# Four fused attention layers: media attention by halves of the head pairs with zero-padded queries, and three f16 products in place of f32 ones in layer 1 and in the media keys and values

## The edit

The q/k/v weights of layer 1 and the key/value weights of both media layers are split into f16 high and low parts (14 more chunks of 512 columns; the highs on ScalarE, the lows on VectorE for layer 1 and layer 2, on GpSimd for layer 3), as are the context, the normed x of layer 1 and the cross queries and keys. Their matmuls become three f16 products. In media attention, half c now holds head pairs 4c to 4c+3 with both heads of each, where it held one head of all eight pairs; the query tile gets a second slot per pair, and each slot is zero in the other head's 64 rows, so that scores contract over 128 rows. The evacuation of q is split between ScalarE (rows 0 to 63) and VectorE (rows 64 to 127), and VectorE clears the padding once a tile (`m_pad`). Weights of layer 3 are loaded as their places come free, not after the last `down`. The orders of all engines, the bank uses and the fillers are new.

```diff
 def l1_qk(g, part):
-    pe.wait_ge(s_w1[1], 16)
-    mm(ps[:, 0:D], [(y_all[g][:, i, k, :], w(i, k)) for i in range(2) for k in range(KD)])
+    pe.wait_ge(s_split[4], QKV_CHUNKS)
+    mm3(ps[:, 0:D], [([yq16[g][:, l, i, k, :] for l in range(2)], split_weight(4, at(i, k), D))
+                     for i in range(2) for k in range(KD)])
...
-def l1_cs(g, c):
+def l1_cs(g):                      # both halves in one call
+    for n, (l, m) in enumerate(((0, 1), (0, 0), (1, 0))):
+        for b in range(NB):
+            for c in range(NC):
+                own = of_sequence(c)
+                nc.tensor.matmul(ps[c][of_sequence(b), :], qc16[g][own, l, of_sequence(b)],
+                                 Kc[g][own, m, b].rearrange("p h s -> p (h s)"), start=n == 0, stop=n == 2)
...
 def m_k(n, g, c):
-    pe.wait_ge(s_wm[n - 2][0], 16)
+    context(g)
+    pe.wait_ge(s_kv[n], KV_CHUNKS // 2)
     for i in range(4):
-        last = mm(ps[:, i * P:(i + 1) * P], [(WKV[n][:, f:f + P], cT[g])])
+        last = mm3(ps[:, i * P:(i + 1) * P], [(kv_weight(n, f, P), [c16[g][:, l, :] for l in range(2)])])
...
 def m_s(n, g, c):
-    for i in range(NC):
-        read(pe, f"k{i}.{n}", g)
-        read(pe, f"q{i}.{n}", g)
+    read(pe, f"k{c}.{n}", g)
+    read(pe, f"q{c}.{n}", g)
+    pe.wait_ge(s1[g]["pad"], 1)
-    own = of_sequence(c)
-    for r in range(PR):
-        for b in range(NB):
-            nc.tensor.matmul(ps[of_sequence(b), r * S:(r + 1) * S], Q[g][own, r, of_sequence(b)], KMt[n][g][own, r, b, :], ...)
+    for j in range(NJ):
+        r = c * NJ + j
+        for a in range(2):
+            at = (2 * j + a) * S
+            for b in range(NB):
+                nc.tensor.matmul(ps[of_sequence(b), at:at + S], Q[g][:, r, a, of_sequence(b)], KMt[n][g][:, r, b, :], ...)
...
 def m_pv(n, g, c):
-    for i in range(NC):
-        read(pe, f"v{i}.{n}", g)
-        read(pe, f"t{i}.{n}", g)
+    read(pe, f"v{c}.{n}", g)
+    read(pe, f"t{c}.{n}", g)
...
 # ScalarE
+def kv_high(n, i):
+    act.wait_ge(s_wm[n - 2][0], 16)
+    copy(kv_parts(n, i)[0], WKV[n][:, i * CHUNK:(i + 1) * CHUNK]).then_inc(s_kv_high[n], 1)
 def m_q(n, g, c):
-    nc.scalar.activation(Q[g][:, c * NJ:(c + 1) * NJ, :], ps[:], ACT.Copy, scale=HDM ** -0.5)
+    nc.scalar.activation(Q[g][of_sequence(0), c * NJ:(c + 1) * NJ, 0, :], ps[of_sequence(0), :], ACT.Copy, scale=HDM ** -0.5)
...
 # VectorE
+def kv_low(n, i):
+    nc.vector.tensor_tensor(low, WKV[n][:, i * CHUNK:(i + 1) * CHUNK], high, ALU.subtract).then_inc(s_kv[n], 1)
+def m_pad(g):
+    dve.wait_ge(filled[n], v)        # the last "down" of the tile
+    for a in range(2):
+        last = clear(Q[g][of_sequence(a), :, 1 - a, :])
+def m_q(n, g, c):
+    nc.vector.tensor_scalar(Q[g][own, c * NJ:(c + 1) * NJ, 1, :], ps[own, :], HDM ** -0.5, None, ALU.mult)
...
 # SyncE: the weights of layer 3
-for g in range(NT):
-    n, v, _, _ = counts["down", g]
-    sp.wait_ge(filled[n], v)
-for (a, z), done in zip(WM_PARTS[1:], s_wm[1][1:]):
+for uses, (a, z), done in zip((("qk0", "qk1", "v"), ("gu0",), ("gu1",), ("gu2",)), WM_PARTS[1:], s_wm[1][1:]):
+    for use in uses:
+        for g in range(NT):
+            n, v, _, _ = counts[use, g]
+            sp.wait_ge(filled[n], v)
     sp.dma_start(wA[:, W4 + a - WM_Q:W4 + z - WM_Q], A["w3"][:, a:z]).then_inc(done, 16)
```

More of the change, by code:

```diff
@@ L57 @@
 W0_CTX, W0_MEM, W0_GATE, W0_N = 0, NT * P, NT * P + D, NT * P + D + 4 * D
-W1_QKV, W1_DENSE = 0, 2 * KD * 3 * D
+CHUNK, SHIFT = 512, 2
+W1_QKV = SHIFT * CHUNK
+W1_GU = W1_QKV + 2 * KD * 3 * D
+QKV_CHUNKS = (W1_GU - W1_QKV) // CHUNK
+GU_N = 2 * 2 * KD * 2 * P
+GU_CHUNKS = GU_N // CHUNK
+W1_DOWN = W1_GU + NI // 2 * GU_N
+W1_DENSE = W1_DOWN + NI * 2 * D
+CHUNKS = (W1_DENSE - W1_GU) // CHUNK
 W1_CQ = W1_DENSE + KD * 2 * D
@@ L269, in split_parts, with kv_parts, kv_weight @@
             return parts[:, 0:CHUNK], parts[:, CHUNK:2 * CHUNK]
+        def kv_parts(n, i):
+            parts = WKV16[n][:, i * CHUNK:(i + 1) * CHUNK].bitcast(F16)
+            return parts[:, 0:CHUNK], parts[:, CHUNK:2 * CHUNK]
+        def kv_weight(n, at, size):
+            i, a = divmod(at, CHUNK)
+            return [w[:, a:a + size] for w in kv_parts(n, i)]
         def loaded_chunk(n, i):
@@ L342, in _ @@
             a, z = WM_PARTS[0]
-            parts[1:1] = [(wB[:, a:z], A["w2"][:, a:z], s_wm[0][0])]
+            parts[1:1] = [(WKV[2], A["w2"][:, a:z], s_wm[0][0])]
             parts[3:3] = [(WKV[3], A["w3"][:, a:z], s_wm[1][0])]
-            parts += [(wB[:, a:z], A["w2"][:, a:z], done) for (a, z), done in zip(WM_PARTS[1:-1], s_wm[0][1:-1])]
             for to, src, done in parts:
                 sp.dma_start(to, src).then_inc(done, 16)
+            sp.wait_ge(s_kv[2], KV_CHUNKS)
+            sp.wait_ge(s_kv[3], KV_CHUNKS)
+            for i in (1, 3, 4):
+                a, z = WM_PARTS[i]
+                sp.dma_start(wB[:, a:z], A["w2"][:, a:z]).then_inc(s_wm[0][i], 16)
             for g in range(NT):
@@ L372, in mm, with mm3 @@
                 return last
+            def mm3(out_ap, terms, start=True, stop=True):
+                return mm(out_ap, [t for (ah, al), (bh, bl) in terms for t in ((ah, bl), (ah, bh), (al, bh))], start, stop)
             def part_of(use, g, part, parts):
@@ L463, in l1_v @@
                         for k in range(KD):
[L464 to L467, removed]
+                            high, low = (yq16[g][:, l, i, k, of_sequence(b)] for l in range(2))
+                            for n in range(3):
+                                for a in range(2):
+                                    w_high, w_low = split_weight(4, (i * KD + k) * 3 * D + 2 * D + a * P, P)
+                                    x, w = ((high, w_low), (high, w_high), (low, w_high))[n]
+                                    last = nc.tensor.matmul(ps[of_sequence(a), b * P:(b + 1) * P], x, w,
+                                                            start=i + k + n == 0, stop=i + k == KD and n == 2)
                 last.then_inc(done, 1)
@@ L544, in l1_ckv @@
                 last.then_inc(done, 1)
-            def l1_cs(g, c):
-                ps, done = fill(pe, f"c{c}", g)
+            def l1_cs(g):
+                ps, done = [None] * NC, [None] * NC
+                for c in range(NC):
+                    ps[c], done[c] = fill(pe, f"c{c}", g)
                 pe.wait_ge(s1[g]["ckeys"], 1)
                 read(pe, "cq", g)
-                own = of_sequence(c)
-                for b in range(NB):
-                    last = nc.tensor.matmul(ps[of_sequence(b), :], qT[g][own, 0, of_sequence(b)], Kc[g][own, b].rearrange("p h s -> p (h s)"),
-                                            start=True, stop=True)
-                last.then_inc(done, 1)
+                for n, (l, m) in enumerate(((0, 1), (0, 0), (1, 0))):
+                    for b in range(NB):
+                        for c in range(NC):
+                            own = of_sequence(c)
+                            last = nc.tensor.matmul(ps[c][of_sequence(b), :], qc16[g][own, l, of_sequence(b)],
+                                                    Kc[g][own, m, b].rearrange("p h s -> p (h s)"), start=n == 0, stop=n == 2)
+                            if n == 2 and b == NB - 1:
+                                last.then_inc(done[c], 1)
             def l1_cpT(g, c):
@@ L617, in m_v @@
                 ps, done = fill(pe, f"v{c}.{n}", g)
-                pe.wait_ge(s_wm[n - 2][0], 16)
+                context(g)
+                pe.wait_ge(s_kv[n], KV_CHUNKS)
                 for b in range(NB):
-                    for a in range(2):
-                        at = WM_V + a * INNER // 2 + c * D
-                        last = mm(ps[of_sequence(a), b * D:(b + 1) * D], [(cT[g][:, of_sequence(b)], WKV[n][:, at:at + D])])
+                    high, low = (c16[g][:, l, of_sequence(b)] for l in range(2))
+                    for i in range(3):
+                        for a in range(2):
+                            w_high, w_low = kv_weight(n, WM_V + a * INNER // 2 + c * D, D)
+                            x, w = ((high, w_low), (high, w_high), (low, w_high))[i]
+                            last = nc.tensor.matmul(ps[of_sequence(a), b * D:(b + 1) * D], x, w, start=i == 0, stop=i == 2)
                 last.then_inc(done, 1)
@@ L681, in m_wo @@
                 last = mm3(ps[:, 0:D], [(parts(at16[g], m), split_weight(n, WM_O - WM_Q + m * D, D))
-                                        for m in range(c, PR, NC)], start=c == 0, stop=c == NC - 1)
+                                        for m in range(c * NJ, (c + 1) * NJ)], start=c == 0, stop=c == NC - 1)
                 if done:
@@ L1081, in _ @@
-            l1_qT(0)
-            m_v(2, 0, 1)
+            setup_gates()
+            l0_tanh(0)
+            l1_ckv(0)
+            l0_context(1)
+            kv_high(2, 0)
+            l0_squares(0)
+            kv_high(2, 1)
+            kv_high(2, 2)
+            l0_tanh(1)
+            kv_high(2, 3)
```

(126 more changed lines are left out.)

505 lines of the change are left out of this document (247 added, 258 removed), and 48 rows, old and new, of the table BANK_USES.

## The program it belongs to

```python
# L0: memory read with a gate, RMS norm
# L1: x = rms_norm(h); mixed = where(vm, x @ v_qkv, x @ l_qkv)      # 256 -> 3*256, two experts, masked
#     q, k, v = split(mixed); rotary; causal attention, 16 heads of 16; dense by the same mask
#     ci = rms_norm(h); cq = ci @ cq_w; ck, cv = split(ctx @ ckv_w)  # cross attention, 16 heads of 8
#     gated feed-forward 256 -> 688 -> 256 for both experts, chosen by vm
# L2, L3 (media attention, twice):
qn = layernorm(x, g, b)
q = qn @ Wq * 64 ** -0.5                # 256 -> 1024
k, v = split(media @ Wkv)               # 128 -> 2*1024: media does not depend on x
attn = softmax(where(mask, q @ k.T, min))    # 16 heads of 64, 64 keys
x = x + tanh(attn_gate) * ((attn @ v) @ Wo)
x = x + tanh(ff_gate) * (gelu(layernorm(x) @ W1) @ W2)   # 256 -> 1024 -> 256
```

## Where the time went without the edit

| | |
|---|---|
| median of 3 runs | 190.52 us (189.61 to 190.54) |
| the profiled execution's own time | 189.87 us |
| its span, slowest core (core 5) | 187.8 us; the cores 184.5 to 187.8 us |
| granted TensorE clock by core | 0.972 to 1.000 |
| PE (matmul) busy | 173.1 us, 92%, 2059 instructions |
| PEld (weight load) busy | 132.1 us, 70% |
| DVE busy | 103.2 us, 55% |
| ACT busy | 112.1 us, 60% |
| POOL busy | 75.6 us, 40% |
| chain that ended last | PE 67%, ACT 10%, DMA 7%, issue 6%, DVE 5%, POOL 4% |
| read from HBM | 19.41 MB |

### One profiled run, no edit

One profiled execution on the slowest core, in us unless ns is written; L12 is line 12 of the kernel. 1 busy time (PEld: TensorE's weight loads), 2 busy tenths in 40 slices (PEclk: granted clock), 3 DMA queues, 4 the chain that ended last, 5 costly groups with the idle time before them and its releaser, 6 DMA issues.

```text
span 187.8 us, 5159 instructions; the slowest of 8 cores (184.5 to 187.8 us)
## 1 busy us (share of the span) xinstructions
PE 173.1 (92%) x2059; PEld 132.1 (70%) x2059; DVE 103.2 (55%) x239; ACT 112.1 (60%) x333; POOL 75.6 (40%) x88
## 2 busy tenths in 40 slices
PE   7699999999999989999999969998898989999894
PEld 3477785773756729779867758786887677777792
DVE  0144449966769238427764653735456355956531
ACT  2333462747779878565445486558855597846640
POOL 5001613934854362769531150186621712244100
PEclk9999999999999999999999995589999999999999
DMA  5999999999000000003305995000000000000001
GB/s 128 262 289 297 324 347 343 335 338 344 24 0 0 3 0 5 0 5 110 117 2 155 265 284 195 3 0 3 0 5 0 0 3 3 0 3 0 3 2 56
DMA packets 4121, 19.99 MB, mean 106 GB/s; under 512 B 705, under 2 KB 1666, under 8 KB 2178
## 3 DMA queue, kind: packets, MB, share of 16 engines
q1 hardware_dynamic: 4098, 19.67, 33.5%
HBM read 19.41 MB, written 0.26 MB: 105 GB/s over the span
## 4 chain that ended last, share of the span: by engine, by line
PE 67%; ACT 10%; DMA 7%; issue 6%; DVE 5%; POOL 4%; SPq 0%; DVEq 0%; ACTq 0%; POOLq 0%
PE bank_B L371 15%; PE bank_C L371 13%; PE bank_A L371 11%; DMA wA<-in_w 4%; PE bank_D L371 3%; DMA cst<-in_constants 3%; PE bank_B L655 3%; PE bank_C L673 2%; ACT bank_B L938 2%; POOL wA L1664 2%; PE bank_A L489 2%; PE bank_A L673 1%; PE bank_A L497 1%; PE bank_C L497 1%; ACT pT L1024 1%
## 5 line engine op out<-in xcount | busy, mean ns | idle before, releaser
L1664 POOL TENSOR_TENSOR wA<-wA 128x512 f16<-128x512 f32 x34 | 39.4, 1165 | 49.8 <-ACT wA L867 29.9
L1664 POOL TENSOR_TENSOR wB<-wB 128x512 f16<-128x512 f32 x16 | 18.6, 1168 | 3.3 <-ACT wB L867 3.3
L938 ACT ACTIVATE bank_B<-bank_B,mx 128x64 f32<-128x64 f32 x48 | 14.0, 300 | 1.5 <-DVE mx L1359 1.5
L371 PEld LDWEIGHTS bank_B<-k,wA 128*128 128x128 f16 x240 | 13.7, 98 | 1.7 <-DVE k L1407 1.4
L371 PE MATMUL bank_B<-k,wA 128*128 128x128 f16 x240 | 14.1, 219 | 0.6 <-DVE k L1407 0.6
L1635 POOL TENSOR_TENSOR stats<-stats,neghalf 128x1 f32<-128x1 f32 x8 | 4.4, 554 | 24.1 <-ACT pT L879 24.1
L1670 POOL TENSOR_TENSOR stats<-stats,neghalf 128x1 f32<-128x1 f32 x8 | 4.4, 550 | 20.3 <-DVE stats L1249 20.3
L371 PE MATMUL bank_C<-wA,at 128*128 128x256 f16 (+1 forms) x76 | 10.9, 291 | 0.1
L867 ACT ACTIVATE wA<-wA 128x512 f16<-128x512 f32 x16 | 9.9, 629 | 1.6 <-DMA wA<-in_w 1.6
L938 ACT ACTIVATION_READ_ACCUMULATOR bank_B<-bank_B,mx 128x1 f32 x48 | 10.6, 220 | 0.0
L867 ACT ACTIVATE wB<-wB 128x512 f16<-128x512 f32 x16 | 10.0, 633 | 0.1
(11 more groups left out here) (323 smaller groups left out, 431.4 us busy)
## 6 DMA issues: line engine op xcount, KB each, us to landing
wA<-in_w SPq DMA_DIRECT2D x7, 1024.0 KB, 15.6
wB<-in_w SPq DMA_DIRECT2D x6, 1024.0 KB, 23.5
wA<-in_w SPq DMA_DIRECT2D x2, 1536.0 KB, 20.6
wA<-in_w SPq DMA_DIRECT2D x1, 768.0 KB, 17.5
w<-in_w_gate SPq DMA_DIRECT2D x1, 512.0 KB, 6.9
w<-in_first SPq DMA_DIRECT2D x1, 256.0 KB, 3.0
xT<-in_x_T SPq DMA_DIRECT2D x1, 256.0 KB, 2.9
x<-in_x_rows SPq DMA_DIRECT2D x1, 256.0 KB, 6.7
```

The lines of the kernel that those rows point to most:

```text
L371: last = nc.tensor.matmul(out_ap, lhsT, rhs, start=start and i == 0, stop=stop and i == len(terms) - 1)
L938: last = nc.scalar.activation(ps[:, own], ps[:, own], ACT.Exp, bias=mx[c][g][:, 0, h:h + 1], accum_out=mx[c][g][:, 1, h:h + 1])
L1664: nc.gpsimd.tensor_tensor(lo, loaded_chunk(n, i), hi, ALU.subtract).then_inc(s_split[n], 1)
```

## A guess before measuring

TensorE was taken to bound the kernel where most of the change acts. Some 10 us saved, less 3 us of new waits, plus 1 us gained, less 1 us moved into gaps, gave 7 us: 183.5 us, between 179 and 189 us.

## On the chip

Faster: a run takes 1.4% less time than it did.

The time after is 187.36 us, the median of 4 runs (186.58 to 189.22), beside 190.44 us (189.61 to 190.54) for the kernel before. The ratio is 0.9863, with a 95% interval from 0.9824 to 0.9902. The change makes the kernel 3.1 us faster. The forecast was 7 us, 183.5 us. The range, 179 to 189 us, holds the time.

What follows compares the result with a forecast made beforehand.

Steps and rivals of the forecast that it cites:

- The prices of the products: Layer 1's q/k/v, media keys and values, cross scores: three f16 products instead of f32 take some 10 us from TensorE.
- a key call and a value call: Key and value calls: each 0.35 us cheaper, eight times, so 2.8 us for keys and 2.8 us for values.
- a q or k call: Layer 1: each such call goes from 1.85 to 1.4 us, 0.45 saved four times, 1.8 us.
- the cross scores: Cross scores: 2 x 1.08 us a tile become about 1.1 us, saving 2 us in all.
- Its work there goes straight into the end: From 24 to 40 us TensorE is busy for all 16.00 us, so its work there counts directly in the kernel's time.
- less 1 us: Taken off the 8 us sum, for work that moves into gaps, leaving 7 us.
- 3 us of new waits: 14 more splits on ScalarE, VectorE and GpSimd, plus padding and half of each q evacuation on VectorE, cost 3 us.
- the engine to fear: Layer 1: VectorE, at 80% already, delays rope and softmaxes, and TensorE starves; slower by over 0.5% had chance 0.09.
- The clock: Starved TensorE's clock falls to 0.57, some 5 us each time, about 193 us with two; slower by over 0.5%: 0.09.
- The fall that was feared: A granted clock drop to 0.57 after VectorE delays layer 1 and TensorE starves, costing some 5 us each time.
- The halves and the earlier loads: Media softmaxes: halves starting alone, and layer 3's weights no longer arriving just before the first softmax, gain 1 us.

## Looking back

### Why the forecast had the direction right and the size wrong

**The main cause.** The change made the kernel 3.1 us faster (190.44 to 187.36 us) and not 7, because most of the time that TensorE was spared turned into waiting. TensorE lost 8.5 us of busy time over the span (169.8 to 161.3 us, on one core of each kernel at full clock). Before layer 1's feed-forward its busy time fell from 59.21 to 52.57 us, its idle time rose from 1.15 to 7.45 us, and the stage went from 60.36 to 60.02 us. Of the 3.1 us about 1.2 us came on cores whose clock never fell, whose span went from 183.4 to 182.2 us. The rest is the slowest core, 4.8 us above those cores before and 3.35 us above them after, and most of that distance is the granted clock.

**The prices of the products: right in the sum.** The forecast summed 10 us: a key call and a value call 0.35 us cheaper each, a q or k call 0.45, the cross scores 2 us in all. The traces have the key call at 0.68 us where it was about 1.0, the q or k call at 1.47 where it was 1.89, and the cross scores of a tile at 0.85 us where they were 2.16, so 2.6 us for both tiles. A value call saved 0.24 us only. TensorE's busy time is 8.5 us lower over the span, with all else that the change did to it.

**"Its work there goes straight into the end": this is the step that failed.** TensorE was busy for 16.00 of 16.00 us from 24 to 40 us, and the forecast took from this that what it loses there the kernel gains, less 1 us. But beside it ran a chain of copies, norms, rotary and softmax, spread over ScalarE, VectorE and GpSimd, that was little shorter. Once TensorE was relieved, this chain set the pace: 6.3 us of new idle time in one stage. Three runs show it.

- With a fourth product in each of these calls TensorE had 6.35 us more to do in the stage, 58.92 us and so about the 59.21 us of the old kernel, and the stage grew by only 3.0 us. Cores at full clock took 185.55 us instead of 182.2. So the cheaper products are worth some 3.35 us, where TensorE has 7.15 us less to do over the span (168.5 to 161.3 us).
- With one product left of three, the transposes of the norm at 26 us started at the same moment (26.08 against 26.06 us), at a clock of 1.00 up to there and with 2.86 us less for TensorE to do; their wait for ScalarE grew from 0.94 to 2.89 us. Behind that the clock fell, and the kernel, two start fillers included, took 189.96 us instead of 185.84.
- With the 14 new splits cut to two columns each, TensorE was still idle for 5.3 us of the stage, which took 57.59 us, only 2.8 us less than in the old kernel.

**"3 us of new waits": near, but they came on top.** The forecast had 14 more splits of weights into a high and a low part, and the padding, as the price. In the kernel with a fourth product, where TensorE's work is that of the old kernel and all else is that of the new one, cores at full clock took 185.55 us against 183.4 in the old one: 2.2 us. With the splits cut to two columns each they took 180.2 us where they took 182.2, and the transposes at 25 us waited for nothing: 2 us. Both are near the 3 us. What they leave of the 3.35 us above is the 1.2 us that a core at full clock gained. The forecast named VectorE as the engine to fear, at 80% busy. It was ScalarE that filled up: from 24 to 40 us it went from 6.82 to 14.33 us busy, VectorE from 12.72 to 12.35.

**The end of the stage hardly moved.** From the cross scores of tile 0 to the feed-forward there were 16.6 us before (54.23 to 70.86), 16.1 after (52.92 to 69.00) and 16.1 with the narrow splits (50.97 to 67.04), while TensorE's work in it fell from 15.6 to 12.4 us. It is softmax, values, norm, transposes and split in a row, for which fewer product cycles do little.

**The clock: taken as a risk only, and it was part of the gain.** The forecast had it on the losing side alone, with 5 us for each fall and 193 us for two. As the price of one fall on one core that was near: the core of the new kernel that fell longest took 187.4 us, where those at full clock took 182.2. But the clock of 0.57 from 112 to 124 us was in the time to beat, and after the change it is 1.00 there. How much that stretch costs was measured apart: seven extra matmuls ahead of it in the old kernel, themselves 1.3 us on the path, held the clock at 1.00 on 31 of 32 cores and made the kernel 2.1 us faster (190.57 to 188.44 us), so the fall cost the kernel an estimated 3.4 us. The fall that was feared did come in the new kernel, earlier than thought: at 15 to 22 us core 5 had a clock of 0.51, after TensorE had waited 2.18 us for a DMA. Two extra matmuls at the start, which the old kernel had, remove it and 1.5 us with it (187.36 to 185.84 us). So the clock cost the old kernel about 3.4 us and costs the new one about 1.5 us; with the 1.2 us of the cores at full clock this makes up the 3.1 us. "TensorE: Matmul & The Clock Gate" in the Trainium skill says under "What's actually happening" that the gate has the two states of 1.2 and 2.4 GHz, set by how busy the array has recently been, and that its timing runs free of the kernel's start, so that one kernel differs from run to run. The traces agree: in one execution of one kernel, core 4 had 1.00 (2.4 GHz) and core 5 had 0.51 (1.2 GHz but for a moment) in the same seven microseconds.

**The halves and the earlier loads: not shown.** The forecast had 1 us for both. ScalarE's wait for layer 3's weights ahead of media layer 2's softmax did shrink, from 1.59 to 0.36 us. Media layer 3 took 39.3 us in both kernels. Media layer 2 went from 49.0 to 47.7 us, and 1.76 us of the 49.0 were two pauses that the profile puts down to no engine, so without them it would have been no longer before than after. Five of the eight cores of the old kernel's profile had such a pause, and none of the cores of the new one that kept full clock; part of the 1.2 us may be that. To make each tile wait for both halves again, with two evacuations moved to suit, cost 21 us (206.76 us); this tells of the new order and not of the halves. There is also a new cost in it: TensorE waits 1.03 us and 1.12 us for VectorE, once in the last of layer 1 and once ahead of media scores, each time behind two padding instructions of 0.91 us in VectorE's queue. No run took the padding away.

**What stays open.** What makes the clock of a core fall is not settled. From 100 to 112 us core 4 of the new kernel had TensorE busy for 9.97 of 12 us and kept 1.00 behind it, while core 5 of the old one had 9.68 of 12 us and fell. At the start of the new kernel core 5 fell after a wait of 2.18 us and core 1 without one of over 1.2 us. Nor is it shown which part of the change holds the clock in media layer 2. Nor was the chain of the three other engines shortened as a whole, so that the length of layer 1 without it isn't known; that the chain is the limit is shown by how little the stage follows TensorE's work, and by the 2 us of the splits. That the 5.3 us of idle time left without them come from bare dependence is argued from the waits and not shown by a run.

### What to carry to other kernels

An engine that is busy all the time is the limit only down to the next chain: before counting its saved time in full, look in the same stretch for how busy the others are and how long the bare chain of dependent steps is, and count the saving beyond it in part at most; here about half of it arrived. Compare cores at full clock with each other and the slowest cores with each other, because the two answer different questions, work and clock. When an order is made anew, keep or put anew the filler matmuls ahead of the waits, since two of them here were worth 1.5 us, and all else of the change 1.2 us on a core at full clock.

### What the runs showed of the hardware

- Three f16 products in place of one f32 product take about 0.6 to 0.8 of the time: 0.68 against 0.89 to 1.09 us from one call to the next for a key call, 1.47 against 1.89 us for a q or k call. With a fourth product little or nothing is left of it: a key call takes 0.91 us (23.75 to 24.66 us on core 5), and a q or k call 1.75 us from one call to the next (30.62 to 32.37), where it took 1.72 in f32 (23.76 to 25.48).
- Taking work from TensorE can cost time. With a third of these products left the clock of every core fell (means 0.919 to 0.963), 48 matmuls took 4.22 us where they take 2.84, and the kernel was 4.1 us slower. The same page of the Trainium skill, under "HAM oscillation — how this bites in real kernels", tells of a kernel that waits often and is throttled again and again; that run agrees: its core 0 had 0.66 from 25 to 30 us, 1.00 from 30 to 35, 0.68 from 40 to 50, 1.00 from 50 to 70 and 0.83 from 70 to 80, and stood at 1.00 throughout with three products and the same fillers.
- Extra matmuls worked although they did not close the gap. In the old kernel they ran behind a wait of 1.75 us and not in it, and the clock still stayed at 1.00 on 31 of 32 cores.
- With all 8 cores at work 48 dense f16 matmuls of 128 columns took 2.84 us at a granted clock of 1.00. The Trainium skill's "TensorE: Matmul & The Clock Gate", section "Seeing it yourself", would have an all-core kernel budget 1.95 GHz for sustained dense matmuls. By that figure the 48 would take an estimated 48 x 128 / 1.95 GHz = 3.15 us. In the profiled executions of the kernels before and after no core shows that level: TensorE of the slowest core was busy for 92 and 88% of the span, and the granted clock was 1.00 or about half. For these the measurement decides, and it is the full clock. It does not rule the level out: in two executions of the kernel with a fourth product, of 205.5 and 205.7 us, cores of one die had a mean clock of 0.82, near the 0.81 of that figure.
- GpSimd takes 1.91 us for an f16 multiplication of 128 x 1024 (mean of four), while an f32 one of the same shape on VectorE, at 38.66 us on core 4, took 1.22 us. No run has the f32 one on GpSimd.
